# Reordering the first stage of a fused attention and feed-forward layer: first batch's keys ahead of values, three places for x, two value products behind the last keys

**Profile.** How to read it: one execution, slowest core, us unless ns; L and a number is a source line. 1 busy time by engine, 2 the same in 40 slices (tenths; PEclk the granted TensorE clock), 3 DMA queues, 4 the chain that set the end, 5 groups by cost and what they waited for, 6 DMA issues and landing times.

```text
span 2806.0 us, 40003 instructions; the slowest of 8 cores (2790.8 to 2806.0 us)
## 1 busy us (share of the span) xinstructions
PE 2730.9 (97%) x14010; PEld 1210.0 (43%) x14010; DVE 1372.1 (49%) x1759; ACT 1461.2 (52%) x1551; POOL 105.7 (4%) x179
## 2 busy tenths in 40 slices
PE   5899999999999999999999999999999999999998
PEld 2444455444333333333333334544444444444443
DVE  3551455553788888877888886620000000000015
ACT  3565566665999999998999994320000000000011
POOL 0000000000000000000000000000000000011100
PEclk9999999999999999999999999999999999999999
DMA  7643333331011001144011006454443433349535
GB/s 180 158 124 80 112 130 133 123 136 60 17 13 16 13 13 17 13 72 74 16 31 43 13 9 100 151 105 76 75 72 64 75 69 67 60 94 135 73 51 195
DMA packets 100193, 214.66 MB, mean 76 GB/s; under 512 B 35272, under 2 KB 64456, under 8 KB 88464
## 3 DMA queue, kind: packets, MB, share of 16 engines
q0 software_dynamic: 50272, 91.91, 20.3%
q1 hardware_dynamic: 49440, 120.14, 14.1%
q10 hardware_dynamic: 288, 0.04, 0.0%
HBM read 281.62 MB, written 22.35 MB: 108 GB/s over the span
## 4 chain that ended last, share of the span: by engine, by line
PE 87%; DVE 5%; DMA 4%; ACT 2%; issue 2%; DVEq 0%; POOL 0%; ACTq 0%; SPq 0%; POOLq 0%
PE S_ps L1128 14%; PE yT_ps L1085 13%; PE opb L1253 11%; PE gu L1224 11%; PE gu L1236 10%; PE kq_ps L1002 10%; PE v_ps L975 7%; PE cps L1192 4%; DVE pacc_sb L620 2%; PE dn_ps L1103 2%; PE tp_ps L958 2%; DMA wv_sb<-wvT 1%; PE ssq_ps L1009 1%; PE gu L1240 1%; PE t_ps L1207 1%
## 5 line engine op out<-in xcount | busy, mean ns | idle before, releaser
L872 ACT ACTIVATE P_sb<-S_ps 128x1536 bf16<-128x1536 f32 (+1 forms) x683 | 936.7, 1464 | 66.6 <-PE S_ps L1128 63.9
L620 DVE TENSOR_TENSOR pacc_sb<-P_sb,pacc_sb 128x1536 f32<-128x1536 bf16 x320 | 562.3, 1757 | 33.3 <-ACT P_sb L872 6.2
L1128 PE MATMUL S_ps<-qth,KV_sb 128*128 128x512 bf16 x2048 | 554.8, 379 | 3.2 <-DVE KV_sb L480 2.0
L1085 PE MATMUL yT_ps<-P_sb,KV_sb 128*128 128x512 bf16 x2048 | 553.9, 379 | 0.1
L929 ACT ACTIVATE hid<-gu 128x512 bf16<-128x512 f32 x86 | 51.4, 597 | 574.5 <-PE gu L1241 574.5
L715 DVE TENSOR_TENSOR hid<-hid,gu 128x512 bf16<-128x512 bf16 x86 | 59.1, 687 | 580.8 <-ACT hid L929 580.8
L1224 PE MATMUL gu<-xn2T,wg_sb 128*128 128x512 bf16 x1376 | 313.5, 381 | 4.1 <-DMA wu_sb<-wu_r 4.1
L1236 PE MATMUL gu<-xn2T,wu_sb 128*128 128x512 bf16 x1376 | 311.0, 379 | 0.0
L1085 PEld LDWEIGHTS yT_ps<-P_sb,KV_sb 128*128 128x128 bf16 x2048 | 200.0, 98 | 243.3 <-issue 1.9
L1253 PE MATMUL opb<-wdq_sb,hid 128*128 128x512 bf16 x1376 | 302.4, 379 | 0.0
L1128 PEld LDWEIGHTS S_ps<-qth,KV_sb 128*128 128x128 bf16 x2048 | 165.8, 97 | 308.2 <-issue 184.9
(11 more groups left out here) (127 smaller groups left out, 1967.7 us busy)
## 6 DMA issues: line engine op xcount, KB each, us to landing
xa<-x_my SPq DMA_DIRECT2D x70, 1024.0 KB, 5.8
wg_sb<-wg_r POOLq DMA_DIRECT2D x43, 512.0 KB, 5.2
wu_sb<-wu_r POOLq DMA_DIRECT2D x43, 512.0 KB, 7.2
wdq_sb<-wd POOLq DMA_DIRECT2D x40, 512.0 KB, 8.7
KV_sb<-wq_r POOLq DMA_DIRECT2D x16, 512.0 KB, 7.2
rdn_sb<-rdd SPq DMA_DIRECT2D x32, 256.0 KB, 4.7
wo_sb<-woT POOLq DMA_DIRECT2D x16, 512.0 KB, 6.3
out<-xa SPq DMA_DIRECT2D x8, 1024.0 KB, 5.6
```

Of the source, the lines that this page charges most:

```text
L620: v.tensor_tensor(pacc_sb[:, :], P[:, :], pacc_sb[:, :], ALU.add).then_inc(pacc_done, 1)
L872: a.activation(P_sb[X % 8][:, 0:n], S_ps[X % 2][:, 0:n], AF.Exp).then_inc(e_done, 1)
L1085: mm = te.matmul(yT_ps[:, :], KVh[:, u // (2 * NKV), NT + kt * 128:NT + (kt + 1) * 128], P_sb[X % 8][:, (T % 3) * 512:(T % 3 + 1) * 512], ...
L1128: mm = te.matmul(S_ps[i % 2][:, (T % 3) * 512:(T % 3 + 1) * 512], KVh[:, h // NKV, kt * 128:(kt + 1) * 128], qth[h % 2][:, qb * 512:(qb + ...
```

**Old kernel.**

| what | value |
| --- | --- |
| time, median of 3 runs (lowest to highest) | 2811.56 us (2807.47 to 2811.73) |
| the profiled execution's own time, its span (slowest core) | 2807.62 us, 2806.0 us |
| spans of the 8 cores | 2790.8 to 2806.0 us |
| TensorE busy, share of the span | 2730.9 us, 97% |
| first slice of 40 (70 us): TensorE, VectorE, ScalarE, DMA in tenths | 5, 3, 3, 7 |
| second slice (70 to 140 us): the same | 8, 5, 5, 6 |
| one statistics instruction (four per tile), mean | 679 ns |
| normalization of a tile, mean | 2094 ns |
| one copy of eight transposes (two per tile), mean | 685 ns |

**Reference program.**

```python
def attn(x):                       # x: (1, 8192, 2048), 16 heads, 4 key/value heads, head size 128
    q, k, v = x @ Wq.T, x @ Wk.T, x @ Wv.T      # split into heads
    q, k = rms_norm(q), rms_norm(k)
    y = softmax(q @ k.T * 128 ** -0.5) @ v
    vn = v / max(norm(v), 1e-12)
    y = y - sum(y * vn, -1) * vn
    return y @ Wo.T
x = x + layernorm(attn(layernorm(x)))
x = x + layernorm(ffn(layernorm(x)))            # ffn: gated, with low-rank experts
```

**Modification.** A third place for x tiles (`xa[2]`) and one extra place for tile 3; the loads wait for an older normalization than before. The keys' weights are loaded ahead of the values' weights; the load of tile 4 waits for the third piece of the values' weights. In batch 0 all four tiles are transposed first, then come the four key products, then the value products; on VectorE the four scalings stand ahead of the statistics of tiles 4 to 6. Batch 1 has its own order on VectorE. In the last batch the last two value products stand behind the last key product. Loads of the first queries' weights wait for two more tiles.

```diff
+    xa.append(at(R0 + 79872, "xa2nd", [128, D], F32))
...
-    xs = [at(KV0 + 16384 * (4 + i) + 6144, f"xs{i}", [128, D], F32) for i in range(2)]
-    xbuf = lambda t: xs[t - 2] if t in (2, 3) else xa[t % 2]
+    xs = at(KV0 + 16384 * 4 + 6144, "xs", [128, D], F32)
+    xbuf = lambda t: xs if t == 3 else xa[t if t < 3 else (t - 1) % 3]
...
             if t >= 4:
-                s.wait_ge(xn_done, t - 1 if t >= 6 else t - 3)
+                s.wait_ge(xn_done, t - 2 if t >= 7 else t - 3)
             if t == 4:
-                s.wait_ge(wk_in[0], 16)
+                s.wait_ge(wv_in[2], 16)
...
     def gpsimd(g):
+        for j in range(NKV):
+            g.dma_start(out=wk_sb[:, j * D:(j + 1) * D], in_=wk_r[j]).then_inc(wk_in[j], 16)
         for c in range(4):
             g.dma_start(out=cat(wv_sb[:, c * 4 * KV:(c + 1) * 4 * KV], 4), in_=rows(wvT)[:, 4 * c:4 * c + 4, :]).then_inc(wv_in[c], 16)
-        for j in range(NKV):
-            g.dma_start(out=wk_sb[:, j * D:(j + 1) * D], in_=wk_r[j]).then_inc(wk_in[j], 16)
...
-                g.wait_ge(xn_done, 7 + h)
+                g.wait_ge(xn_done, 9 + h)
...
         x_stats(0)
         x_stats(1)
+        x_stats(2)
         xT_out(0)
+        x_stats(3)
         xT_out(1)
-        x_stats(2)
-        x_stats(3)
+        xT_out(2)
+        xT_out(3)
...
             if b == 0:
-                xT_out(2)
-                xT_out(3)
+
+                scale(0)
+                scale(1)
+                scale(2)
+                scale(3)
                 x_stats(4)
-                scale(0)
                 x_stats(5)
-                scale(1)
+                xT_out(4)
                 x_stats(6)
-                xT_out(4)
-                scale(2)
+                continue
+            if b == 1:
+                xT_out(5)
                 x_stats(7)
+                xT_out(6)
+                x_stats(8)
+                xT_out(7)
+                x_stats(9)
+                x_stats(10)
+                scale(4)
+                scale(5)
+                xT_out(8)
+                x_stats(11)
+                xT_out(9)
+                scale(6)
                 continue
...
+            if b == 0:
+                x_transposes(1)
+                x_transposes(2)
+                x_transposes(3)
+                job(0)
+                for k in range(1, NKV):
+                    job(k)
+                    squares_sum(k - 1)
+                v_mm(0)
+                squares_sum(3)
+                v_mm(1)
+                v_mm(2)
+                x_transposes(4)
+                v_mm(3)
+                continue
...
-            v_mm(t + 3)
+            v_mm(t + 2 if b == NB - 1 else t + 3)
             squares_sum(i + 3)
+        v_mm(NALL - 1)
```

More of the change, by code:

```diff
@@ L552, in vector @@
                 continue
-            if b != 4:
+            if b != 4 and b != NB - 1:
                 xT_out(t + 1)
@@ L566, in vector @@
             xT_out(t + 4)
-            if b == 1:
+            if b == NB - 2:
                 xT_out(t + 5)
@@ L806, in scalar @@
             i = JOB["k", b, 0]
+            if b == 0:
+                x_norm(3)
+                square(0)
+                square(1)
+                root(0)
+                square(2)
+                root(1)
+                square(3)
+                root(2)
+                v_out(0)
+                root(3)
+                v_out(1)
+                x_norm(4)
+                v_out(2)
+                x_norm(5)
+                v_out(3)
+                x_norm(6)
+                continue
             x_norm(t + 3)
@@ L840, in scalar @@
             v_out(t)
-            if b != 0:
-                x_norm(t + 4)
+            x_norm(t + 4)
             v_out(t + 1)
[L844 to L848, removed]
+            x_norm(t + 5)
+            if b != NB - 1:
+                v_out(t + 2)
             square(i)
@@ L851, in scalar @@
             root(i)
-            x_norm(5 if b == 0 else t + 6)
+            x_norm(t + 6)
             square(i + 2)
             root(i + 1)
-            if b == 0:
-                x_norm(6)
             square(i + 3)
             root(i + 2)
-            v_out(t + 3)
+            v_out(t + 2 if b == NB - 1 else t + 3)
             root(i + 3)
+        v_out(NALL - 1)
         for X in range(NX):
@@ L1046, in tensor @@
                 continue
-            if b != 4:
+            if b != 4 and b != NB - 1:
                 x_transposes(t + 1)
+            elif b == NB - 1:
+                x_transposes(t + 2)
             v_mm(t)
@@ L1051, in tensor @@
                 squares_sum(i - 1)
-            x_transposes(t + 2)
+            x_transposes(t + 3 if b == NB - 1 else t + 2)
             v_mm(t + 1)
@@ L1055, in tensor @@
                 vn_transposes(t - 1)
-            x_transposes(t + 3)
-            v_mm(t + 2)
+            if b != NB - 1:
+                x_transposes(t + 3)
+                v_mm(t + 2)
             job(i)
-            if b >= 1:
-                x_transposes(t + 4)
+            x_transposes(t + 4)
             job(i + 1)
@@ L1064, in tensor @@
             squares_sum(i + 1)
-            if b == 0:
-                x_transposes(4)
             job(i + 3)
             squares_sum(i + 2)
-            if b == 1:
+            if b == 1 or b == NB - 2:
                 x_transposes(t + 5)
-            v_mm(t + 3)
+            v_mm(t + 2 if b == NB - 1 else t + 3)
             squares_sum(i + 3)
+        v_mm(NALL - 1)
         def values(X, u):
```

**Effect.** The kernel needs nearly the same time, 0.32% less.

The changed kernel takes 2802.38 us (median of 8 runs) against 2812.71 of the kernel before in the same comparison. The ratio of the undisturbed runs is 0.9968, 95% interval 0.9956 to 0.9981: 9.0 us faster (0.0032 times 2811.56), 5.3 to 12.4 by the interval. The profiled execution took 2802.01 us, its slowest core (core 7) spanned 2800.4 us; the mean span of the 8 cores fell from 2798.5 to 2791.1.

The account below looks back on a forecast made before the run. The prediction took TensorE to set stage A's pace, idling in the first two batches. It counted 8.5 us there and 1 us at the stage's end: 2811.6 less 9.5, so 2802 us, range 2794 to 2809.

Parts of the forecast that it names:

- The waits for the scaling: Stage A, first two batches: squares' sums wait for scalings behind late tiles' statistics, 3.04 and 4.64 us; the change reorders this.
- The start: Start of stage A: fourth tile lands at about 31 us beside the keys' weights, first key product at about 41.
- the 9 us: Between fourth tile's landing and first key product: statistics, normalization, transposes at the low clock and copies, about 9 us.
- From there to the end of the second batch: First key product to second batch's end: near 62 us of work plus 2.5, ending about 105.5 instead of 114.1.
- 2.5 for the rest: First two batches: some 2.5 us for the low clock and tile four's statistics, which start behind four scalings.
- The gain of 8.5: First two batches of stage A: second batch ends at about 105.5 instead of 114.1, counted as 8.5 us gained.
- The end of the stage: End of stage A: a value product covers the scores' 2.01 us scaling wait, the first exponential comes last; 1 us gained.
- The way to the other side: First two batches: fourth tile held to about 45 us, second batch's transposes starved, its end at 119, kernel 2817 us.

**Why the prediction was right.**

The prediction was 2802 us (2794 to 2809); the kernel took 2802.38, 0.9968 of the time before (0.9956 to 0.9981), which is 9.0 us of 2811.56.

**The main cause.** In the kernel before, the first batch's key results were held up by a ring over two engines: scaling (VectorE), next tile's statistics (VectorE), its normalization (ScalarE), square and root of the next key (ScalarE), next scaling. A turn took 8.57 us, two of them on every core, and TensorE, which needs 3.67 us per key product and sum, waited for it at the one PSUM bank of the sums: 6.0 us in the mean of the cores, with work at the low clock behind (a value product of 5.30 us instead of 3.62). Another 3.0 us went ahead of the first turn, where the first square stood behind the normalization of tile 4, whose load came late. The change puts the four scalings ahead of the statistics, and the value products behind the keys, so that they fill the time in which the next tiles are normalized; a third place for x brings those tiles in time. All in all TensorE loses 10.1 us less behind its first key product (5.3 instead of 15.4, counted against work at full pace: the ring's 6.0, the 3.0 and 3.1 less of slower work, most of it at the low clock, against 1.9 of a new wait for tile 4) and 2.7 more ahead of it, because it waits for the fourth tile. The first two batches end 7.4 us earlier for it (the third starts at 106.1 instead of 113.5, mean of 8 cores; at 106.3 instead of 112.1 in a second pair of traces, both from one chip), and the mean span of the cores fell by the same 7.4 (2798.5 to 2791.1).

**The parts, as built, only work together.** With two turns of the ring put back into the changed kernel the third batch started at 114.7, and the kernel took 2809.29 us; with the values ahead of the keys again, at 112.5, because TensorE stood 8.82 us for tile 4; with two places for x, at 111.2, because the loads of tiles 6 to 8 came late. VectorE's and ScalarE's new orders with values first and two places gave 116.5, worse than the kernel before. The third place alone gave 110.9 on the chip on which the kernel before had 112.1 and the changed one 106.3: about 1.1 us of the 5.7 are its own by these traces, and 4.6 need the reordering; the mean span of the cores shows nothing of the 1.1 (2794.6 before, 2794.7 with the third place alone, 2789.1 with the whole change).

**The waits for the scaling: right in the first batch, but for another reason.** The prediction named them as what the change removes (3.04 us in the first batch and 4.64 in the second, on one core) and put them down to statistics of tiles that come late. In the first batch only the tile ahead of the ring came late; at the two waits for the scaling no statistics waited for a load, and the cause was the ring, which the prediction did not see as one. In the second batch the late tile was the reason, and the third place alone took that wait from 0.4 to 4.6 us down to 0.42 on every core; but the changed kernel has it at 1.57 (0.42 and 1.15), by its own order, where the kernel before had 1.54 in the mean of the cores. There nothing was gained.

**The start: too late by 3.5 to 5 us.** The prediction shared the DMA engines evenly between x and the keys' weights, and had the fourth tile at about 31 us and the first key product, 9 us of work later, at about 41 (31 and 9 make 40). VectorE began that tile's statistics at 26.9 on the profiled core (26.8 to 29.8 on all), the 9 us held (9.2), and the first key product stood at 36.1 on the profiled core, 37.5 in the mean. That the order of the weights makes the tile come later is right: 24.3 to 27.3 us from issue to landing on the 8 cores, and 18.2 to 20.4 with the same places for x but the values' weights first. The Trainium skill, "DMA: Bandwidth & Descriptors", section "Queues, rings and completion order", says that each DMA engine goes round the queues packet by packet; the later landing beside the longer rows of the keys' weights fits that, but no run here isolates the rows' length.

**From there to the end of the second batch: too short by 3 us.** 62 us of products, sums and transposes, and 2.5 for the rest, had been counted. The work was right; but on the slowest core the last value product ended 67.8 us behind the start of the first key product, with only seven of the eight sums done. 2.3 of the rest were the low clock (the first two key products took 9.34 us, 7.07 at full clock), 1.92 tile 4, whose statistics stand behind four scalings, and 0.64 waits in the second batch (0.42 and 0.22); the eighth sum then waited 1.15 more. The two errors cancelled for the most part, which is luck: 105.5 was forecast for the end, 103.9 measured on that core and 106.1 in the mean for what comes next. The gain of 8.5 had been taken on one core that was 1.7 us later than the mean; the mean gained 7.4.

**The end of the stage: oversized.** 1 us was counted. The scores' waits fell from 2.41 us (2.01 for the scaling, 0.40 for an exponential) to 1.04, but the last batch's new order costs 0.95 in waits for its own tiles (0.22 and 0.73) and 0.15 in one slower set of transposes. That leaves 0.3. This part of the change had no run of its own; the two pairs of traces show 0.5 and 0.1 between the start of the third batch and the hundredth matmul of the scores.

**The way to the other side** (the fourth tile held back to 45 us, the second batch starved) did not come about in the changed kernel. Starved transposes are what the changed order shows with two places for x: waits of 3.09 and 0.79 us at the transposes of tiles 6 and 7.

What stays open: between the 7.7 us that stage A explains (7.4 and 0.3) and the 9.0 of the times lies 1.3; 7.7 is inside the interval of 5.3 to 12.4; the slowest core is not the same one in each execution. On the second chip the ratio was 0.9968 again, but without one run of 2825.75 us the averages of the kernel before (12 runs) and of the changed one (5 runs) are 2806.8 and 2799.8 us, and those of the cores' mean span 2796.4 and 2790.0: 7.0 and 6.3 us. So that the forecast met the time to the microsecond is luck; what the two comparisons show is a gain of some 6 to 9 us. The keys' products and the keys' weights were always moved together, and an order that takes the ring apart but leaves tile 4's statistics ahead of the first scaling was not run. The later loads of the queries' weights cost nothing that the traces show: from the third batch's first value product to the first query product it is 69.0 us in both kernels.

**What to carry to other kernels.**

When two engines hand work to each other in turn, follow one turn through both timelines and compare it with what the engine that sets the pace needs: here 8.57 us against 3.67, in a stretch in which VectorE was busy for 26.0 and ScalarE for 29.9 of 50 us. Taking such a ring apart moves a wait rather than removing it, unless other work fills the time (here the value products) and the input is there earlier (here the third place); the place alone was worth about 1 us at most, the engines' order with neither of them nothing. Start the work that has the long tail first, and leave the work without one to cover it.

**What the runs showed of the hardware.**

A wait of TensorE can cost more than its length. After 8.82 us without work, with the first batch's values ahead of its keys, the granted clock from 72 to 77 us was 0.50, that is 1.2 of 2.4 GHz, sixteen transposes took 1.86 us instead of 1.06 and a value product 4.38 instead of 3.62. The Trainium skill, "TensorE: Matmul & The Clock Gate", section "What's actually happening", has the same two levels and says that an idle array falls back to the lower one; the rows agree. In the kernel before, the value product behind a wait of 2.92 us took 5.30 us, with a granted clock of 0.72 from 66 to 72 us. Behind the wait of 1.92 us for tile 4 in the changed kernel nothing of this shows: the transposes took 1.05 us and the product after them 3.62.

The record of the clock does not show all of it. At the start of the changed kernel the granted clock reads 1.00 from 36 to 40 us, yet only ten matmuls of the first key product stand in these 4 us, and 18 of the same size in the next 4 us, also at 1.00 (the two key products took 9.34 us, 7.07 at full pace); the durations, not the clock's record, tell it.
